# Layer 1 attention of a two-layer transformer step: score maxima from stacked scores, exponentials keys-first, in four query quarters

**Profiler page.** The page is one execution under the profiler, slowest core; times in us unless marked ns, Lnnn a source line. Parts: engine busy times, 40 slices in busy tenths (PEclk is TensorE's granted clock), DMA queues, the critical chain, the costliest instruction groups (busy, mean ns, idle before and its releaser), DMA issues.

```text
span 327.8 us, 6256 instructions
## 1 busy us (share of the span) xinstructions
PE 283.1 (86%) x2454; PEld 210.3 (64%) x2461; DVE 257.1 (78%) x521; ACT 187.5 (57%) x306; POOL 128.0 (39%) x140
## 2 busy tenths in 40 slices
PE   7798888678999699549989997989999998899993
PEld 6574877667988344216668486557677775677771
DVE  3697798999798759897779889569799899865651
ACT  1258798595110358352169466297577884757650
POOL 2048899719901100000206534011566353344352
PEclk9999999999999999987999999999999999999998
DMA  6606448300001910000000000000000000010001
GB/s 211 250 2 158 92 131 211 73 2 2 4 0 35 404 76 0 0 2 0 1 0 2 0 3 0 2 0 0 3 0 0 0 3 0 0 34 1 0 0 32
DMA packets 9252, 14.21 MB, mean 43 GB/s; under 512 B 923, under 2 KB 8379, under 8 KB 8840
## 3 DMA queue, kind: packets, MB, share of 16 engines
q1 hardware_dynamic: 9224, 13.82, 13.9%
HBM read 13.21 MB, written 0.61 MB: 42 GB/s over the span
## 4 chain that ended last, share of the span: by engine, by line
DVE 32%; PE 26%; issue 15%; POOL 14%; ACT 10%; DMA 2%; POOLq 0%; SPq 0%; DVEq 0%; ACTq 0%
DVE hidl L1235 5%; POOL work L277 4%; DVE gmx L1041 3%; PE ps L608 3%; POOL hidl L1655 3%; PE ps L619 3%; PE ps L502 3%; POOL yT L1676 2%; DVE xn L823 2%; DVE work L277 2%; ACT work L1294 2%; DMA maski<-in_mask_row 2%; PE ps L632 2%; PE ps L373 2%; ACT steps L1357 1%
## 5 line engine op out<-in xcount | busy, mean ns | idle before, releaser
L1491 ACT ACTIVATE steps<-ps,p 128x512 f32<-128x512 f32 x64 | 43.9, 695 | 19.5 <-PE ps L712 14.4
L502 PE MATMUL ps<-tabs,steps 128*128 128x64 bf16 (+1 forms) x1200 | 43.9, 198 | 9.6 <-ACT steps L1357 3.8
L1235 DVE TENSOR_TENSOR hidl<-steps,hidh 128x512 fp32r<-128x512 f32 x48 | 38.7, 827 | 17.1 <-ACT hidh L1294 16.7
L502 PEld LDWEIGHTS ps<-tabs,steps 128*128 128x128 bf16 x1200 | 42.6, 98 | 11.5 <-issue 6.0
L1655 POOL TENSOR_TENSOR hidl<-steps,hidh 128x512 fp32r<-128x512 f32 x16 | 20.6, 1288 | 64.8 <-DVE hidh L1229 64.8
L1294 ACT COPY work<-ps 77x512 f32<-77x512 f32 (+1 forms) x58 | 32.1, 580 | 21.7 <-PE ps L619 9.7
L1542 POOL TENSOR_TENSOR rstd<-var,mhalf 128x4 f32<-128x4 f32 x8 | 8.1, 1014 | 74.4 <-DVE var L817 74.3
L373 PE MATMUL ps<-wsel,identb 128*128 128x512 bf16 x90 | 24.8, 412 | 6.6 <-DVE gmx L1041 6.3
L733 PE MATMUL ps<-hidh,w2h 128*128 128x512 f32 x64 | 27.0, 422 | 1.7 <-POOL hidl L1655 0.8
L1357 ACT ACTIVATE steps<-work,p 128x1024 bf16<-128x1024 int8 x24 | 27.0, 1150 | 1.3 <-DMA work<-places 1.3
L1294 ACT COPY xT<-ps 128x512 f32<-128x512 f32 (+1 forms) x11 | 6.0, 546 | 37.3 <-PE ps L367 20.1
(11 more groups left out here) (226 smaller groups left out, 627.3 us busy)
## 6 DMA issues: line engine op xcount, KB each, us to landing
work<-in_w SPq DMA_DIRECT2D x2, 2048.0 KB, 10.1
work<-places SPq DMA_DIRECT2D x8, 240.0 KB, 4.1
p<-in_pack SPq DMA_DIRECT2D x1, 1184.0 KB, 10.6
work<-places SPq DMA_DIRECT2D x4, 192.0 KB, 4.4
sel<-in_sel SPq DMA_DIRECT2D x1, 640.0 KB, 8.2
work<-places SPq DMA_DIRECT2D x4, 160.0 KB, 3.0
p<-in_pack SPq DMA_DIRECT2D x1, 602.0 KB, 5.1
work<-places SPq DMA_DIRECT2D x4, 144.0 KB, 4.0
```

The costliest lines, as they stand in the source:

```text
L502: ins = mm(ps[:, 4 + q, (o * HO + h0) * 32:(o * HO + h1) * 32], steps[:, u % 2, t, o, q * P:q * P + P], tabs[:, b, part, at * 32:(at + h1 ...
L1235: v.tensor_tensor(hidl[:, n % 2, j, :], hid[:, j, :], hidh[:, n % 2, j, :].bitcast(F32), ALU.subtract).then_inc(hid_l, 1)
L1491: s.activation(hid[:, j, :], bank(3 + m % 4 if m % 4 < 3 else 0), ACT.Gelu, bias=f2("b1")[:, e * EJ + j:e * EJ + j + 1]).then_inc(h_sb, 1)
```

**Timings so far.**

| | before |
|---|---|
| time, median of 3 runs | 328.86 us (328.61 to 330.47) |
| profiled execution, its own time | 329.62 us |
| span of the profiled execution | 327.8 us |
| PE busy | 283.1 us (86%) |
| PE weight load busy | 210.3 us (64%) |
| DVE busy | 257.1 us (78%) |
| ACT busy | 187.5 us (57%) |
| POOL busy | 128.0 us (39%) |
| PE / DVE / ACT / POOL busy in the 14 us from 168 us | 14.0 / 13.0 / 12.6 / 6.6 us |
| the same in the 37 us from 225 us (experts) | 35.8 / 32.4 / 27.8 / 19.0 us |

**Computes.**

```python
def _L1_xattn_ref(X_e, Xc_e, W_Q, W_K, W_V, W_fc):
    Q = (X_e @ W_Q.T).reshape(N, L, H, DH_QK).transpose(0, 2, 1, 3)
    K = (Xc_e @ W_K.T).reshape(N, Lc, H, DH_QK).transpose(0, 2, 1, 3)
    V = (Xc_e @ W_V.T).reshape(N, Lc, H, DH_V).transpose(0, 2, 1, 3)
    scores = jnp.einsum('nhld,nhmd->nhlm', Q, K) * scale
    A = jax.nn.softmax(scores, axis=-1)
    ctx = jnp.einsum('nhlm,nhmd->nhld', A, V)
    ctx = ctx.transpose(0, 2, 1, 3).reshape(N, L, D_V)
    return ctx @ W_fc.T
...
x = x + _L0_xattn_ref(ctx_1024, ctx_1024, _layernorm(x, axis=-1), mask_BxS2_if0, ...)
x = x + _L0_ffn_ref(_layernorm(x, axis=-1), ...)
x = x + _L1_xattn_ref(_layernorm(x, axis=-1), ctx_1024, ...)
x = x + _L1_ffn_ref(_layernorm(x, axis=-1), ...)   # 8 experts of 512, top 2
```

**Modification.** The keys of layer 1 are split in a rounded part and a remainder and stacked, by twelve small DMA copies, as three groups of 32 rows (high, high, low) for each four heads, times a head mask; 32 more rows hold minus one for the row's head. The queries are split likewise and brought into the matching order (high, low, high) by matmuls with a picking matrix (`pick`), and copied to `q_stack` by ScalarE and VectorE. The scores are made once queries-first from 96 rows (`scores`), only for the maxima (`tops`). The maxima of a quarter of the queries (256) are split, transposed and placed as rows 96 to 127 of `q_stack`. The scores are then made a second time keys-first from all 128 rows (`shifted_T`), which gives scores less maximum; ScalarE takes the exponential straight from PSUM into `probs`, and the values of the quarter follow. The transposes of the probabilities and their copies, and the subtraction on VectorE, are gone. ScalarE instead of VectorE copies the values out. The first twelve weight blocks are split by GpSimd alone. The diff is cut to its core.

```diff
@@ -48,6 +48,9 @@
 CH = 2 * FJ
 SCB = 4
 HT = 2 * NT
+ROWS = 3 * SCB * HD
+QUARTERS = range(NT // 2)
+PAIR = H // 2
 SYM = (0, 1, 2)
 SPREAD = 2
...
@@ -156,7 +163,7 @@
         terms = work[:, 10240:20480].rearrange("p (j i n) -> p j i n", j=NT, i=2 * NK)
         raw = work[:, 10240:20480].bitcast(I8).rearrange("p (s t n) -> p s t n", s=len(UNITS) - SPREAD, t=TO)
         ffn = work[:, 0:4 * FJ * T].rearrange("p (a n) -> p a n", a=4)
-        pT = work[0:M, 0:H * S].rearrange("p (h q) -> p h q", h=H)
+        probs = work[0:M, 0:H * S].rearrange("p (u h q) -> p u h q", u=2, h=H)
         w2 = work[:, 12288:16384].rearrange("p (e d) -> p e d", d=D)
         w1 = work[:, 16384:20480].rearrange("p (e f) -> p e f", f=FF)
         tv, ta, tb = (work[:, 8192 + i * NT * HK:8192 + (i + 1) * NT * HK].rearrange("p (t n) -> p t n", n=HK)
@@ -166,8 +173,18 @@
         w1l = split_over("w1l", [P, E, FF], work_at + 4 * 16384)
         w2h = [split_over(f"w2h{i}", [P, E // 2 * EJ, D], at) for i, at in enumerate((tabs_at, sel_at))]
         w2l = split_over("w2l", [P, E * EJ, D], work_at + 4 * 12288)
-        hidh = split_over("hidh", [P, 2, EJ, 512], work_at)
-        hidl = split_over("hidl", [P, 2, EJ, 512], work_at + 4 * 4096)
+        hidh = [split_over(f"hidh{i}", [P, EJ, 512], work_at + 4 * 4096 * i) for i in range(2)]
+        hidl = [split_over(f"hidl{i}", [P, EJ, 512], work_at + 4 * (4096 * i + 2048)) for i in range(2)]
+        top_rows = split_over("top_split", [P, 2, 2, H], rows_at)
+        kx_at, k_high_at, k_low_at = coef_at, coef_at + 2496, coef_at + 3136
+        kx = nc.alloc_sbuf_tensor_at("kx", [P, H // SCB, B * M], F32, offset=kx_at)
+        k_high = split_over("k_high", [P, B * M], k_high_at)
+        k_low = split_over("k_low", [P, B * M], k_low_at)
+        pick = split_over("pick", [P, 2, H // SCB, ROWS], coef_at)
+        k_stack = split_over("k_stack", [P, H // SCB, B, SCB * M], sel_at)
+        q_stack = [split_over(f"q_stack{i}", [P, H // SCB, 512], at) for i, at in enumerate((steps_at, qT_at + 4 * T))]
+        q_high = [split_over(f"q_high{i}", [P, 512], at) for i, at in enumerate((prod_at, qT_at))]
+        q_low = [split_over(f"q_low{i}", [P, 512], at + 4 * 512) for i, at in enumerate((prod_at, qT_at))]
         xTh = split_over("xTh", [P, T], qT_at)
         xTl = split_over("xTl", [P, T], prod_at)
 
...
+        ctT = late[:, 2 * H * M:2 * H * M + 4 * S].rearrange("p (u g q) -> p u g q", u=2, g=4)
+
         wT = tabs[:].rearrange("p b c n -> p (b c n)").bitcast(F32)[:, 0:3 * F].rearrange(
             "p (w d) -> p w d", d=P)
...
@@ -346,6 +363,12 @@
             store_positions(1)
             fetch(1)
             fetch(2)
+            sp.wait_ge(k_split, 2)
+            heads = SCB * HD
+            for g in range(H // SCB):
+                for i, part in enumerate((k_high, k_high, k_low)):
+                    sp.dma_start(kx[heads * i:heads * i + heads, g, :],
+                                 part[heads * g:heads * g + heads, :].bitcast(F32)).then_inc(kx_in, 16)
             sp.wait_ge(cT_ps, 3)
             sp.dma_start(w1[:], w1_in).then_inc(w1_in_s, 16)
             sp.dma_start(w2[:], w2_in).then_inc(w2_in_s, 16)
...
@@ -588,58 +611,87 @@
 
             def queries(c):
 
-                rows_to_T(2, c, 6)
-                if c == 0:
-                    keep_warm(2, identb[:], warm)
                 pe.wait_ge(xT_sb, 4 + c + 1)
                 if c == 1:
-                    pe.wait_ge(q_sb, 4)
-                for n, b, t0, t1 in Q1_PARTS[c]:
-                    mm(ps[:, b, (t0 - 4 * c) * P:(t1 - 4 * c) * P], f2("wq1"), xT[:, t0 * P:t1 * P],
-                       start=True, stop=True, skip_group_check=True).then_inc(q_ps, 1)
+                    pe.wait_ge(q_low_done, 1)
+                mm(bank(7), f2("wq1"), xT[:, c * 512:c * 512 + 512], start=True, stop=True).then_inc(q_ps, 1)
+
+            def stack(c, i, g0=0, g1=4):
+
+                for g in range(g0, g1):
+                    if i == 0 and c == 1 and g == 0:
+                        pe.wait_ge(stack_act, 1)
+                    if i == 0 and c == 1 and g == 1:
+                        pe.wait_ge(stack_dve, 1)
+                    ins = mm(ps[0:ROWS, STACK_BANKS[c][g], :], pick[:, i, g, :], (q_high, q_low)[i][c][:],
+                             start=(i == 0), stop=(i == 1))
+                    if i == 1:
+                        ins.then_inc(stack_ps, 1)
 
             def scores(u):
 
                 t, hf = u // 2, u % 2
+                if u == 0 or u == 1:
+                    pe.wait_ge(stack_act, hf + 1)
+                    pe.wait_ge(stack_dve, hf + 1)
+                if u == HT // 2:
+                    pe.wait_ge(stack_act, 6)
                 if u >= 2:
                     pe.wait_ge(s_read, u - 1)
                 for g in range(2):
-                    h = 8 * hf + SCB * g
-                    ins = mm(ps[:, 2 * hf + g, 0:SCB * M], qT[:, t * P:t * P + P],
-                             k1b[:, t // QT, h:h + SCB, :].rearrange("p h m -> p (h m)"), start=True, stop=True)
+                    ins = mm(ps[:, 2 * hf + g, 0:SCB * M], q_stack[t // QT][0:ROWS, 2 * hf + g, (t % QT) * P:(t % QT) * P + P],
+                             k_stack[0:ROWS, 2 * hf + g, t // QT, :], start=True, stop=True)
                 ins.then_inc(s_ps, 1)
 
-            def probs_T(u):
-                pe.wait_ge(p_exp, u + 1)
-                for g in range(2):
-                    n = 2 * u + g
-                    if n >= 2:
-                        pe.wait_ge(pT_sb, n - 1)
-                    for j in range(SCB):
-                        ins = tr(ps[0:M, 4 + g, j * P:j * P + P], pr[:, u % 4, SCB * g + j, :], ident)
-                    ins.then_inc(pT_ps, 1)
-
-            def values(b, g0=0, g1=4):
-
-                pe.wait_ge(v1_one, 1)
-                pe.wait_ge(pT_sb, 4 * QT * (b + 1))
-                for g in range(g0, g1):
-                    n = 4 * b + g
-                    if g >= 2:
-                        pe.wait_ge(c1_sb, n - 1)
-                    for j in range(4):
-                        h = 4 * g + j
-                        ins = mm(ps[32 * j:32 * j + 32, 6 + g % 2, :], v1[:, b, 32 * h:32 * h + 32], pT[:, h, :],
-                                 start=True, stop=True)
+            def tops_T(r):
+
+                pe.wait_ge(top_split, r + 1)
+                for i in range(2):
+                    at = (r % 2 * 2 + i) * P
+                    ins = mm(ps[ROWS:P, 5, at:at + P], top_rows[:, i, :, :].rearrange("p i h -> p (i h)").bitcast(F32), ident,
+                             start=True, stop=True)
+                ins.then_inc(top_ps, 1)
+
+            def shifted_T(r, p):
+
+                b, n = r // 2, PAIR * r + p
+                g, j = p // 2, p % 2 * 2
+                if p in (0, 2):
+                    pe.wait_ge(top_sb, 2 * r + p // 2 + 1)
+                if n == 0:
+                    pe.wait_ge(stack_act, 4)
+                if n >= 2:
+                    pe.wait_ge(p_exp, n - 1)
+                for i in range(2):
+                    ins = mm(ps[0:M, 4 + p % 2, i * 256:i * 256 + 256], k_stack[:, g, b, (j + i) * M:(j + i + 1) * M],
+                             q_stack[b][:, g, r % 2 * 256:r % 2 * 256 + 256], start=True, stop=True)
+                ins.then_inc(x_ps, 1)
+
+            def values(r, g):
+
+                b = r // 2
+                pe.wait_ge(p_exp, PAIR * r + 2 * g + 2)
+                if r == 0 and g == 0:
+                    pe.wait_ge(v1_one, 1)
+                    pe.wait_ge(stack_act, 6)
+                if r and g % 2 == 0:
+                    pe.wait_ge(c1_row, 2 * (r - 1) + g // 2 + 1)
+                if r == 2 and g == 0:
+                    pe.wait_ge(c1T_sb, 1)
+                if r == 2 and g == 2:
+                    pe.wait_ge(xres1, 1)
+                for j in range(4):
+                    h = 4 * g + j
+                    ins = mm(ps[32 * j:32 * j + 32, 6 + g // 2, g % 2 * 256:g % 2 * 256 + 256], v1[:, b, 32 * h:32 * h + 32],
+                             probs[:, r % 2, h, :], start=True, stop=True)
+                if g % 2:
                     ins.then_inc(c1_ps, 1)
 
-            def values_rows(b, q):
-
-                pe.wait_ge(c1_sb, 4 * b + 4)
-                if q >= 2:
-                    pe.wait_ge(c1_row, 4 * b + q - 1)
+            def values_rows(r, i):
+
+                pe.wait_ge(c1_sb, 2 * r + 2)
                 for g in range(4):
-                    ins = tr(ps[:, 6 + q % 2, g * P:g * P + P], ctT[:, g, q * P:q * P + P], ident)
+                    ins = tr(ps[:, 6 + i, g * P:g * P + P], ctT[:, r % 2, g, i * P:i * P + P], ident)
                 ins.then_inc(cr_ps, 1)
 
             def context1_T(c):
@@ -657,28 +709,64 @@
                              start=(t % 4 == 0), stop=True, skip_group_check=True)
                 ins.then_inc(o1_ps, 1)
 
+            rows_to_T(2, 0, 6)
+            keep_warm(2, identb[:], warm)
```

(309 more changed lines are left out.)

14 lines of the change are left out of this document (5 added, 9 removed).

**Forecast.** No engine alone was to set the pace of a quarter; the loop of maxima, transpose, placing and exponential adds waits. From 328.9 us, 8 us for the earlier first Gelu and 1 us for fewer row transposes gave 320 us, range 315 to 326.

**Outcome.** Run time went up by 2.9%.

The changed kernel takes 339.3 us (338.51 to 342.64); its ratio to the kernel before is 1.029, with a 95% interval of 1.023 to 1.035. It is slower by about 10 us. Some executions of every kernel here come out longer at a lower clock; the ratios leave these out, the medians hold them. The profiled execution took 338.51 us, with a span of 336.4 us against 327.8 us before.

The account below looks back on a forecast made before the run.

Parts of the forecast that it names:

- what the change removes: Layer 1 attention: all 128 transposes, their 32 copies and the sixteen subtractions were to go.
- the first quarter: First 256 queries of layer 1 attention: put at 7.5 us, like every quarter.
- 7.5 us for each later quarter: Layer 1 attention: TensorE 6.5, VectorE 6.3, ScalarE about 6 us a quarter; with waits 7.5 us, 30 us in all.
- The sum: Layer 1 attention: the estimate for a quarter, with about 6.5 us of TensorE, and 30 us for all four.
- the 0.2 us that had been estimated for one: Score matmuls of layer 1: at most 0.2 us for a split single-pass one of 308 or 256 columns.
- the rival explanation: Theory B of the experiments: waits among maxima, placing and exponentials set the quarters' pace at any clock; no chance given.
- the first exponential: End of the longer prelude (split queries, sixteen stacking matmuls, copies, four reductions) in layer 1 attention: put at 172.5 us.
- layer 0 stays as it is: Layer 0, ahead of the changed attention: the prediction gave no term for any change there.
- The side named for slower: Layer 1 attention: serial loop at 10.5 us a quarter, prelude 3 us more, ending at 335 us; slower had chance 0.07.
- the 8 us: End of layer 1 attention: first Gelu at 206.8 us instead of 214.7 us, about 8 us earlier, passed to the end.

Follow-up runs that it names:

- the six variants: Changed kernel with fillers, new VectorE order, both, both plus later GpSimd splits, those splits alone, or fillers plus later splits; ratios 1.001, 1.029, 1.010, 1.007, 1.030, 1.016.

**Why the prediction was wrong.**

It forecast 320 us, some 9 us faster; the kernel takes 339.3 us, some 10 us slower. Some 8 to 9 of the 19 us between the two are TensorE's clock; the rest is a stage that gains almost nothing even with the clock kept, and some time lost outside it.

**The main cause is TensorE's clock: the step that failed is that every TensorE time was taken from rows at the full clock.** The change turns a stage in which TensorE had been full (13.99 of 14 us from 168 us) into one that begins with a serial chain: maxima on VectorE, their split, a transpose, placing, the first keys-first scores. TensorE was busy for only 1.74 us between 172 and 176 us, and its granted clock then was 0.50 to 0.53 (1.2 GHz) until about 197 us. With ten filling matmuls around the first maxima, and two waits that place them, the clock stayed at 1.00, the first two quarters took 7.3 and 9.0 us instead of 10.9 and 12.2 us, and the kernel took 331.6 us, a ratio to the kernel before of 1.001 (0.997 to 1.006) instead of 1.029 (1.023 to 1.035). So with the clock kept the whole of the measured loss is gone, within that interval. The prediction never asked whether the new stage would keep the clock.

**Right: what the change removes. Right in part by luck: the first quarter.** The 128 transposes, their copies and the subtractions are gone. With the clock kept the first quarter took 7.3 us, where 7.5 us had been said for each; but it is the one quarter that has no values of a quarter before to make.

**Wrong: 7.5 us for each later quarter.** The sum had 6.5 us of TensorE for a quarter and 30 us for the four. With the clock kept, the second quarter took 9.0 us and the third 10.9 us, and all four about 33.2 us (178.67 us to the last exponential, which ends at 211.9 us). Part of it is work that the sum sized too low: in the second quarter TensorE was busy for 7.82 of 8.98 us. The 24 score matmuls, at the 0.2 us that had been estimated for one, leave 1.7 us of the 6.5 us for all else, and the values of a quarter alone are four pieces of 0.57 us, 2.3 us in the chain. (The kernel before took 3.8 us in its chain for the values of twice as many queries.) In the third quarter it comes on top that the context transpose, the projection and the residual sum of the first half stand in line on TensorE, ScalarE and VectorE. Chain of waits of the kernel with the filling matmuls, second quarter, then the end of the third:

```profile
187.44 0.57 PE ps L685 x8
188.01 0.40 PE ps L666 x2
...
189.56 0.65 PE ps L694 x4
...
201.88 1.17 PE ps L708 x8
203.08 0.70 DVE xr L1247
203.80 0.19 DVE top_split L1227
```

(L685 are the values, L666 the keys-first scores, L694 the transposes of the values, L708 the projection.) Here the split of the last maxima stands behind the residual sum. But with VectorE's instructions reordered so that the split goes ahead of it, that quarter gained 0.4 us and the kernel nothing: with the fillers and the new order it had a ratio of 1.010, and with the new order alone 1.029, as without it. The waits of VectorE's order, the rival explanation, are not what the loss is made of.

**Wrong: the first exponential.** It was to start at 172.5 us and started at 177.0 us in the changed kernel. Of the 4.5 us, 1.2 us is the later start of the stage. About 1.4 us is two VectorE instructions on 128x32, 1.75 us where the same two take 0.37 us once GpSimd's weight splits run later. The prediction had asked of these splits only whether they are done before their use. Moving them alone shortened the way to the first exponential by 1.6 us, but did not bring the clock back (0.63 from 176 to 187 us, 0.56 from 187 to 197 us) nor the time (ratio 1.030). The rest, 1.9 us, is left for the prelude of stacking, lowering and copying, which no run took apart.

**Wrong: that layer 0 stays as it is.** It was not in the sum at all. GpSimd now waits for the stacked keys, which come by twelve small copies, issued one behind the other from 57.05 to 66.36 us, and then makes the stack and the picking matrix. Timeline of GpSimd in the kernel before, then in the changed one:

```profile
72.36 11.31 POOL L277 TENSOR_TENSOR work<-work,wab 128x256 f32<-128x256 f32 x18 [8.45 <-DVE wab L947]
```

```profile
67.69 5.01 POOL L1757 TENSOR_TENSOR k_stack<-kx,p 128x616 fp32r<-128x616 f32 x4 [7.21 <-issue]
...
74.16 11.32 POOL L294 TENSOR_TENSOR work<-work,wab 128x256 f32<-128x256 f32 x18
```

The 8.45 us in which GpSimd had waited are used up, and the weighted values of layer 0 start 1.8 us later. In the profiles of the six variants, which do not touch this part, they start at 73.0 to 77.7 us, and the last residual sum of layer 0 (its first half) comes 0.1 to 3.9 us later than before; so the size of this loss varies from one execution to the next. That the copies are what GpSimd waits for at 67.7 us was read from the waits and the code, not tried.

**The side named for slower missed the mechanism too.** It was a quarter of 10.5 us by the serial loop, and 335 us. The quarters were in fact 10.9 to 12.2 us, but for the most part by the clock: at the full one the first two are 7.3 and 9.0 us.

**What became of the 8 us.** With the clock kept, the stage from the last residual sum of layer 0 to the first Gelu takes 58.8 us against 59.4 us before; the forecast comes to 51.4 us (first Gelu at 206.8 us, stage begun at 155.4 us). The 7.4 us between are 3.0 us up to the first exponential (20.2 us for 17.1 us), 3.2 us in the four quarters (33.2 us for 30 us) and 1.2 us from the last exponential to the first Gelu (5.5 us for 4.3 us), each rounded. The saving itself was real, on VectorE too: in the kernel before, the chain of waits goes through TensorE only until 182.5 us, and of the 22.6 us from there to 205.1 us it spends 14.4 us on VectorE. Two of its units there:

```profile
193.09 0.80 DVE smax L1116
193.91 0.80 DVE steps L1119
...
195.95 0.80 DVE smax L1116
```

L1119 is the subtraction, which the change removes, and L1116 the maxima, which stay; from one unit to the next it is 2.9 us here, not the 1.91 us of TensorE's work. What was saved in the middle of the stage was paid again in the prelude, in the serial loop of the quarters and at the end.

**What to carry to other kernels.**

When a change replaces a TensorE-full stage by one with fewer matmuls and a serial start, price the new stage at both clocks: look for the stretch in which TensorE will be mostly idle, and what the work behind it costs at half speed. If a new stage shows a clock of 0.5 in the windows, a few filling matmuls in the idle time are the test, and here they were also the mend. And an engine's idle time upstream is a budget: work moved into it should be added up against the wait that it fills. Moving small work out of one collision can move it into another: the later GpSimd splits freed the first maxima and met the last.

**What the runs showed of the hardware.**

- The clock fell behind a stretch in which TensorE was not idle but thinly used (1.74 of 4 us, the longest single idle time 1.25 us), and stayed at half for some 20 us although TensorE is shown busy for 9.84 of 11 and 9.62 of 10 us in it. With the idle time down to about 0.5 us a piece (TensorE busy 2.71 of 4 us) it fell all the same, to 0.50 from 180 us. With filling matmuls in the idle time it stayed at 1.00.
- A VectorE cast of 128x32 took 1.22 us beside a GpSimd subtraction and 0.18 us without it, and the VectorE subtraction of the same size 0.53 us, in another run 1.29 us, for 0.19 us. The GpSimd subtraction took 1.27 us beside the first pair and 1.26 us with VectorE idle.
